# Biases by VectorE in the first batch, and VectorE's mask, slope and long additions in another form in the later ones

## The diff under test

In the first batch the bias of the gate and those of the experts' second layers are no longer added by TensorE, as a matrix product with a row of ones, but by VectorE: the gate's while it copies the logits from PSUM, an expert's with four operations on x ahead of the wait for its product. Their tiles are loaded into all 128 partitions for that. (The gate's bias is added so in every batch; the experts' by VectorE in the first alone.) In later batches the mask is made in 16 operations of 128 columns instead of one of 2048; ScalarE writes the slope times the score, and VectorE takes the larger of that and the score that it forms from PSUM; two additions on x are made in eight operations of 64 columns each instead of one of 512. TensorE's wait after the scores' step is for the masks and no longer for ScalarE's copies, as the PSUM tile is read longer.

```diff
-        b2_sb = sb("b2_sb", [1, E * D])
-        gb_sb = sb("gb_sb", [1, E])
+        b2_sb = sb("b2_sb", [P, E * D])
+        gb_sb = sb("gb_sb", [P, E])
...
# PE, gates
-                    mm(o, xT[:, t * P:(t + 1) * P], gw_sb[:, :], start=True, stop=False)
-                    last = mm(o, ones[:, :], gb_sb[:, :], start=False, stop=True)
+                    last = mm(o, xT[:, t * P:(t + 1) * P], gw_sb[:, :], start=True, stop=True)
# PE, down
-                        mm(o, hid[:, (HC * e + c) % 4, t * P:(t + 1) * P], w2_sb[:, e, c, :],
-                           start=(c == 0), stop=False)
-                    last = mm(o, ones[:, :], b2_sb[:, e * D:(e + 1) * D], start=False, stop=True)
+                        last = mm(o, hid[:, (HC * e + c) % 4, t * P:(t + 1) * P], w2_sb[:, e, c, :],
+                                  start=(c == 0), stop=first and c == HC - 1)
+                    if not first:
+                        last = mm(o, ones[:, :], b2_sb[0:1, e * D:(e + 1) * D], start=False, stop=True)
# PE, late
-                    pe.wait_ge(z_ready, NT * (2 * f + int(step == GRAPH1) + 1))
+                    pe.wait_ge(masked, NT * (2 * f + int(step == GRAPH1) + 1))
# ACT, pair_scores
-                    A(att[:, t, :], src_ps[:, :], ACT.Identity, bias=hx[:, t, D + 1:D + 2])\
-                        .then_inc(z_ready, 1)
+                    if first:
+                        A(att[:, t, :], src_ps[:, :], ACT.Identity, bias=hx[:, t, D + 1:D + 2]).then_inc(z_ready, 1)
+                    else:
+                        A(att[:, t, :], src_ps[:, :], ACT.Identity, bias=hx[:, t, D:D + 1], scale=SLOPE)\
+                            .then_inc(z_ready, 1)
# DVE
+            def pieces(first, width):
+                if first:
+                    return [(slice(0, NT), slice(0, D))]
+                return [(t, slice(w, w + width)) for t in range(NT) for w in range(0, D, width)]
# DVE, mask_pairs
-                c = mark(V.tensor_scalar(neg[:, :, :], adj_sb[:, :, :], 0.0, -NEG_BIG if g else NEG_BIG,
-                                         ALU.is_equal if g else ALU.is_le, ALU.mult))
+                for t in range(NT):
+                    for j in range(1 if first else NT):
+                        w = slice(0, N) if first else slice(j * P, (j + 1) * P)
+                        c = mark(V.tensor_scalar(neg[:, t, w], adj_sb[:, t, w], 0.0, -NEG_BIG if g else NEG_BIG,
+                                                 ALU.is_equal if g else ALU.is_le, ALU.mult))
...
+                    dve.wait_ge(z_ready, NT * (2 * f + g + 1))
+                    for t in range(NT):
+                        cs.append(mark(V.scalar_tensor_tensor(att[:, t, :], src_ps[:, :], hx[:, t, D + 1:D + 2],
+                                                              att[:, t, :], ALU.add, ALU.max)))
# DVE, received
-                after(mark(V.scalar_tensor_tensor(xn[:, :, :], xn[:, :, :], 0.0, xb[:, :, :], ALU.max, ALU.add)))
+                if not first:
+                    dve.wait_ge(elu_in, 2 * f + g + 1)
+                for t, w in pieces(first, 64):
+                    c = mark(V.scalar_tensor_tensor(xn[:, t, w], xn[:, t, w], 0.0, xb[:, t, w], ALU.max, ALU.add))
+                after(c)
# DVE, elu
-                after(mark(V.scalar_tensor_tensor(xb[:, :, :], ex[:, :, :], -1.0, xn[:, :, :], ALU.add, ALU.add)))
+                for t, w in pieces(first, 64):
+                    c = mark(V.scalar_tensor_tensor(xb[:, t, w], ex[:, t, w], -1.0, xn[:, t, w], ALU.add, ALU.add))
+                after(c)
# DVE, choose
-                V.tensor_copy(logits[:, :, :], gate_ps[:, 0:NT * E].rearrange("p (a b) -> p a b", b=E))\
+                V.tensor_tensor(logits[:, :, :], gate_ps[:, 0:NT * E].rearrange("p (a b) -> p a b", b=E),
+                                gb_sb[:, :].unsqueeze(1).to_broadcast([P, NT, E]), ALU.add)\
# DVE, add_expert
+                if first:
+                    for t in range(NT):
+                        c = mark(V.scalar_tensor_tensor(
+                            xb[:, t, :], b2_sb[:, e * D:(e + 1) * D], gate[:, t, e:e + 1],
+                            xb[:, t, :], ALU.mult, ALU.add))
+                    after(c)
+                    dve.sem_inc(turn_dve, 1)
```

More of the change, by code:

```diff
@@ L197, in program @@
         weight_loads = [
-            (wpkT_sb, wpkT), (keysT_sb, keysT), (gw_sb[:, :], gate_w), (gb_sb[:, :], gate_b),
-            (b1_sb[:, :, :], b1), (b2_sb[:, :], b2), (w1_sb[:, :, :], w1), (w2_sb[:, :, :, :], w2),
+            (wpkT_sb, wpkT), (keysT_sb, keysT), (gw_sb[:, :], gate_w), (gb_sb[:, :], gate_b.broadcast_to([P, E])),
+            (b1_sb[:, :, :], b1), (b2_sb[:, :], b2.broadcast_to([P, E * D])), (w1_sb[:, :, :], w1), (w2_sb[:, :, :, :], w2),
             (wq_sb[:, :], wq), (wo_sb[:, :], wo),
@@ L386, in up, with down @@
                        start=True, stop=True).then_inc(up_ready, 1)
-            def down(f, e):
+            def down(f, e, first):
                 pe.wait_ge(gelu_done, HC * (E * f + e + 1))
@@ L394, in down, with early @@
                     for c in range(HC):
-                        mm(o, hid[:, (HC * e + c) % 4, t * P:(t + 1) * P], w2_sb[:, e, c, :],
-                           start=(c == 0), stop=False)
-                    last = mm(o, ones[:, :], b2_sb[:, e * D:(e + 1) * D], start=False, stop=True)
+                        last = mm(o, hid[:, (HC * e + c) % 4, t * P:(t + 1) * P], w2_sb[:, e, c, :],
+                                  start=(c == 0), stop=first and c == HC - 1)
+                    if not first:
+                        last = mm(o, ones[:, :], b2_sb[0:1, e * D:(e + 1) * D], start=False, stop=True)
                 last.then_inc(down_ready, 1)
-            def early(f, step):
+            def early(f, step, first=False):
                 if step in (GRAPH0, GRAPH1):
@@ L407, in early @@
                 if UP + 1 <= step <= UP + E:
-                    down(f, step - UP - 1)
+                    down(f, step - UP - 1, first)
             def late(f, step, attention_next):
@@ L530, in _ @@
             for step in range(STEPS):
-                early(0, step)
+                early(0, step, True)
                 if step == GATE:
@@ L580, in copy_xT, with pair_scores @@
                 A(xT[:, :], tr_ps[:, :], ACT.Copy).then_inc(xT_ready, 1)
-            def pair_scores(f, g):
+            def pair_scores(f, g, first):
                 act.wait_ge(hx_ready, 2 * f + g + 1)
@@ L619, in early @@
                 if step in (GRAPH0, GRAPH1):
-                    pair_scores(f, int(step == GRAPH1))
+                    pair_scores(f, int(step == GRAPH1), first)
                 if UP <= step < UP + E:
@@ L750, in graph_scores @@
                 for g in range(2):
-                    V.tensor_copy(wx[:, g, D:D + 2], bank[7][:, 2 * g:2 * g + 2])
+                    V.tensor_scalar(wx[:, g, D:D + 1], bank[7][:, 2 * g + 1:2 * g + 2], SLOPE, None, ALU.mult)
+                    V.tensor_copy(wx[:, g, D + 1:D + 2], bank[7][:, 2 * g + 1:2 * g + 2])
                     last = V.tensor_copy(wsrc[:, g, :], bank[7][:, 2 * g:2 * g + 1].to_broadcast([P, P]))
@@ L783, in normalise, with mask_pairs @@
                 last.then_inc(xn_ready, 1)
-            def mask_pairs(f, g):
+            def pieces(first, width):
+                if first:
+                    return [(slice(0, NT), slice(0, D))]
+                return [(t, slice(w, w + width)) for t in range(NT) for w in range(0, D, width)]
+            def mask_pairs(f, g, first):
                 if g == 0:
                     dve.wait_ge(adj_in, 16 * (f + 1))
-                c = mark(V.tensor_scalar(neg[:, :, :], adj_sb[:, :, :], 0.0, -NEG_BIG if g else NEG_BIG,
-                                         ALU.is_equal if g else ALU.is_le, ALU.mult))
-                cs = []
[L793 to L796, removed]
+                for t in range(NT):
[3 more added lines that the diff above has]
+                                                 ALU.is_equal if g else ALU.is_le, ALU.mult))
+                cs = []
+                if first:
+                    for t in range(NT):
+                        dve.wait_ge(z_ready, NT * (2 * f + g) + t + 1)
+                        cs.append(mark(V.scalar_tensor_tensor(att[:, t, :], att[:, t, :], SLOPE, att[:, t, :],
+                                                              ALU.mult, ALU.max)))
+                else:
+                    dve.wait_ge(z_ready, NT * (2 * f + g + 1))
+                    for t in range(NT):
+                        cs.append(mark(V.scalar_tensor_tensor(att[:, t, :], src_ps[:, :], hx[:, t, D + 1:D + 2],
+                                                              att[:, t, :], ALU.add, ALU.max)))
                 if g == 0:
@@ L826, in right_side, with received @@
                     V.memset(hx[:, :, D:D + 1], 1.0).then_inc(rhs_ready, 1)
-            def received(f, g):
+            def received(f, g, first):
```

(32 more changed lines are left out.)

## What the kernel has to compute

```python
x = x + _L0_gnn_ref(_layernorm(x), adj, W, a)
    # e = leaky_relu(s1[:, :, None] + s2[:, None, :], 0.2); att = where(adj > 0, e, -9e15)
    # softmax(att, axis=1); einsum('bij,bjo->bio', att, h); elu
x = x + _L0_ffn_ref(_layernorm(x), Wg, bg, W1, b1, W2, b2)
    # gate_scores = x @ Wg + bg; the top 2 of 8 experts; y = gelu(x @ W1 + b1) @ W2 + b2
    # out = sum of y over the chosen experts
x = x + _L1_gnn_ref(_layernorm(x), adj, W, a)
    # e = where(adj != 0, exp(-leaky_relu(s + d, 0.2)), 0); (e @ Hh) / rowsum; elu
x = x + _L1_ffn_ref(_layernorm(x), Wq_pk, pk_keys, Wq, keys_table, values_table, Wo)
    # for each of 8 heads: 16 row numbers by product keys, a weighted sum of those
    # rows of keys_table and values_table, causal attention, @ Wo
```

## Baseline

| What | Value |
|---|---|
| Profiled execution: its own time, its span | 10269.66 us, 10267.9 us |
| Busy: PE, DVE, ACT, POOL | 7364.3 us, 5564.4 us, 4097.5 us, 7658.0 us |
| Chain that ended last, by engine | POOL 67%, issue 23%, PE 5%, DVE 3% |
| One indirect DMA on POOL: shortest, median, longest | 942, 946, 1892 ns |
| First and last start of an indirect DMA | 136.0 us, 10249.6 us |
| POOL's waits for DVE; for PE | 138.8 us in 17 times, the longest 133.9 us; 4.3 us in 14 times |
| Indirect DMAs over 1.1 us from 8929 to 9580 us | four: 1.63, 1.89, 1.47, 1.23 us, started at 9070.78, 9498.96, 9522.39, 9531.67 us |
| DVE when these four started | mask L790 (twice), additions L850 and L854 |

### Profiler output for the unedited kernel

How to read it: one execution, slowest core, us unless ns; L and a number is a source line. 1 busy time by engine, 2 the same in 40 slices (tenths; PEclk the granted TensorE clock), 3 DMA queues, 4 the chain that set the end, 5 groups by cost and what they waited for, 6 DMA issues and landing times.

```text
span 10267.9 us, 163257 instructions
## 1 busy us (share of the span) xinstructions
PE 7364.3 (72%) x29040; PEld 5620.2 (55%) x29040; DVE 5564.4 (54%) x23827; ACT 4097.5 (40%) x12195; POOL 7658.0 (75%) x8075
## 2 busy tenths in 40 slices
PE   6777767777677776767767677676776767777666
PEld 4555555555555555555555555555555555555544
DVE  5555555555555555555555555555555555555543
ACT  3433444344344443434444344443443444334323
POOL 3777777777777777777777777777777777777777
PEclk8888889888888888988888888898888888888888
DMA  2334333333333333343333333333333333333333
GB/s 77 107 107 114 107 113 108 107 113 107 113 108 108 112 107 114 108 113 107 107 113 108 114 107 107 114 108 113 107 107 113 108 113 107 107 114 108 108 107 102
DMA packets 447971, 1114.81 MB, mean 109 GB/s; under 512 B 146851, under 2 KB 180003, under 8 KB 446532
## 3 DMA queue, kind: packets, MB, share of 16 engines
q0 software_dynamic: 387120, 1057.61, 36.2%
q1 hardware_dynamic: 59796, 46.36, 1.6%
HBM read 1099.19 MB, written 4.19 MB: 107 GB/s over the span
## 4 chain that ended last, share of the span: by engine, by line
POOL 67%; issue 23%; PE 5%; DVE 3%; POOLq 1%; ACT 1%; DMA 0%; SPq 0%; DVEq 0%; ACTq 0%
POOL rows L309 67%; PE bank L455 2%; PE bank L468 0%; PE bank L395 0%; DMA rows<-table,row_i 0%; PE bank L385 0%; PE bank L397 0%; POOLq L306 0%; PE bank L366 0%; DVE pick L960 0%; DVE pick L963 0%; DVE row_f L966 0%; PE bank L427 0%; PE bank L437 0%; PE bank L471 0%
## 5 line engine op out<-in xcount | busy, mean ns | idle before, releaser
L309 POOL DMA_INDIRECT rows<-table,row_i x8065 | 7656.7, 949 | 2591.7 <-issue 2448.7
L455 PE MATMUL bank<-rows,diag 128*128 128x256 f32 x16384 | 4501.7, 440 | 1612.6 <-DMA rows<-table,row_i 1605.2
L455 PEld LDWEIGHTS bank<-rows,diag 128*128 128x128 f32 x16384 | 3655.7, 226 | 2425.4 <-issue 1616.3
L652 ACT ACTIVATE diag<-ident,wgt 128x128 f32<-128x128 f32 x8192 | 2441.3, 389 | 3.4 <-DVE wgt L981 3.4
L658 ACT ACTIVATE kv<-bank 128x256 f32<-128x256 f32 x512 | 195.6, 382 | 4451.7 <-PE bank L455 4451.7
L918 DVE MAX8 half<-bank 128x8 f32<-128x128 f32 x1024 | 255.8, 290 | 2007.7 <-PE bank L437 1994.5
L960 DVE TENSOR_TENSOR pick<-bank,pos 128x864 f32<-128x864 f32 x512 | 541.4, 1057 | 17.6
L963 DVE TENSOR_TENSOR pick<-pick,bank 128x864 f32<-128x864 f32 x512 | 539.4, 1054 | 17.7
L966 DVE TENSOR_REDUCE row_f<-pick 128x16 f32<-128x864 f32 x512 | 539.1, 1053 | 17.7
L468 PE MATMUL bank<-kT,qT 128*128 128x128 f32 (+3 forms) x1024 | 424.7, 500 | 172.3 <-DVE kT L999 172.3
L665 ACT ACTIVATE prob<-bank,nrow 128x128 f32<-128x128 f32 (+3 forms) x512 | 269.8, 527 | 648.5 <-DVE nrow L987 648.5
(11 more groups left out here) (132 smaller groups left out, 7944.5 us busy)
## 6 DMA issues: line engine op xcount, KB each, us to landing
rows<-table SPq DMA_DIRECT2D x16256, 1.0 KB
rows<-table,row_i POOLq DMA_INDIRECT x8065
adj_sb<-adjT SPq DMA_DIRECT2D x16, 1024.0 KB, 6.1
xb<-x_in SPq DMA_DIRECT2D x16, 256.0 KB, 6.6
out<-yb SPq DMA_DIRECT2D x15, 256.0 KB, 2.8
w_sb<-w SPq DMA_DIRECT2D x2, 1024.0 KB
rows<-wpkT SPq DMA_DIRECT2D x1, 512.0 KB
rows<-keysT SPq DMA_DIRECT2D x1, 512.0 KB
```

The source lines that it names most:

```text
L309: pool.indirect_dma_start(rows[:, GROUP * ring + k, :], None, table, bass.IndirectOffsetOnAxis(ap=row_i[:, par, t, GROUP * g + k:GROUP * g ...
L455: last = mm(kv_ps[:, 0:2 * D], diag[:, t % 2, k, :], rows[:, slot, :], start=(k == 0), stop=(k == TOPK - 1))
L652: last = A(diag[:, t % 2, k, :], ident[:, :], ACT.Copy, scale=wgt[:, par, t, k:k + 1])
```

## Expected

The prediction took GpSimd's indirect gathers to bound the kernel from 136 us to 10249.6 us. It summed 10268.9 - 23 (pieces) - 13.5 (first batch) = 10232 us, range 10222 to 10250.

## Timing with the edit

The kernel needs nearly the same time, 0.25% less.

After the change the kernel takes 10245.26 us (median of 13 runs, 10238.1 to 10247.14) against 10270.15 us before (13 runs, 10264.98 to 10272.77): ratio 0.9975, 95% interval 0.9967 to 0.9984. The time is inside the forecast range, but it is not made up as the forecast said.

A forecast was written before the change was run, and what follows sets the result against it.

The forecast's parts named there:

- the first batch: Ahead of the first gather: 32 bias matmuls of 0.42 us on TensorE go, 13 us, plus about half a microsecond for the gate.
- the pieces: Later batches: mask and additions on x in short operations let the gathers through, giving back about 23 of 27 us.
- What bounds the kernel: From 136 us to 10249.6 us: GpSimd's 8065 indirect gathers, 7656.7 us, with almost no wait for another engine.
- VectorE's added work hides: First batch: the 1.1 us of added VectorE work hide where VectorE idles 4.68 us before the expert's addition.
- The gate: First batch: moving the gate's bias off TensorE saves about half a microsecond.
- three statements: Later batches: the whole mask holds a gather, 128-column pieces seldom; the long additions on x hold too; slope with PSUM brings little.
- the slope from PSUM: Later batches: reading PSUM for the slope brings little, since its long form cost nothing where a gather was hit.
- strongest way to slower: Later batches: 16 mask pieces hold a gather as one 4 us block; 30 masks cost 96 us more, about 10351; slower 0.04.

## Looking back

### Why the prediction was right in its total and wrong in its parts

The main cause of the measured 24.9 us (10270.15 to 10245.26) is the first batch, ahead of the first gather: that gather starts at 115.0 instead of 136.0 us, and the kernel before with the first batch's biases moved and nothing else gained 20.7 us on its own. The change of mask, slope and additions on x gave 2.9 us between the first gather and the last, which is no more than two kernels with the same later batches differed by in their holds (3.4 us). The forecast had put about 13.5 us to the first batch and about 23 to the pieces. The two errors, 7.5 too little and 20 too much, partly cancel, so a total 13 us too low still lay inside the range; that it did is luck.

What bounds the kernel: the gathers, one after the other, with no room between them. That was right. After the first gather GpSimd waited for VectorE and TensorE for 9.2 us in all before the change and for 6.4 us after it.

The first batch: that TensorE sets its pace, and that VectorE's added work hides, was right but for the last expert. For six of the eight VectorE still waits 1.20 us for the product; the last one's product ended at 72.22 us, and VectorE, busy with the added work, came to it at 72.92. The size was off. From the experts' first product to the end of the last addition on x the kernel before took 51.2 us and the kernel after 33.1. The forecast priced a bias by the gap from its start to the next product's, 0.42 us. But the products beside it were slow too: with a one-row product after each pair, the pair took 0.64 us; in an unbroken row it takes 0.445. A tile went from 1.06 to 0.445 us, so a bias cost 0.61, and an expert 5.93 us instead of 3.50. With the same bias as a product over 128 rows a tile took 0.67 us, so it is the one-row form, and not just a third product, that was dear. The granted clock is 1.00 (2.4 GHz) over these experts in either kernel (54 to 92 us before, 50 to 72 us after), so it has no part in that. The gate, at a granted clock of 0.50 (1.2 GHz), gave 2.4 us instead of half a us: from its first product to the experts' first it took 4.63 us (39.00 to 43.63), and takes 2.25 (38.74 to 40.99). "Changing tiling mode (not just tile) drains the TensorE", says the Trainium skill, TensorEngine Tiling (Array Packing), section Key Properties; a drain on either side of the one-row product would look as measured, and no run here shows which mode it runs in.

The pieces: a gather is held for as long as it takes more than the median's 946 ns, and these holds are what the forecast wanted to save in the later batches. Two of its three statements on them held. The mask whole holds a gather, and in pieces seldom (20.3 to 3.1 us); the additions on x in pieces of 64 columns lose 1.5 us instead of 8.5. The third, that the slope from PSUM "brings little, since its long form cost nothing where it was hit", failed, and it is the step that cost the 20 us. The long form cost nothing because a gather that has been held comes out in step with VectorE: its 1.25 us from one to the next is twice an addition's 0.60 and the 0.045 us by which VectorE's next operation then starts later, so that each gather starts as an operation of VectorE does. In the kernel before, the mask's hold set that step, slope and additions followed without a pause, and every gather that started within the row of four additions of the mask in the second graph attention started within 0.01 us of one of the four operations and lost nothing. In the kernel after, the slope reads PSUM and holds no gather for 2.7 us; the gathers run on at their own pace and meet the additions of the mask out of step (13 of 15 start 0.14 to 0.94 us into the row). Those 15 gathers, one in each later batch, are held there by 0.2 to 2.0 us each and 20.3 us in all, 11 of them to the end of the row, where before there were none. With the slope back in SBUF and the rest of the change in place those 20.3 us were gone, while 8.5 appeared at the slope and two long holds, 6.4 us, beside it; with the mask whole and the slope from PSUM there were both, 19.7 at the mask and 20.8 at the additions. So the loss comes with the slope from PSUM, not with the mask's pieces.

The forecast's strongest way to slower, pieces back to back that hold a gather as one block, came about for the mask in three of the 30 rows of pieces only, which held a gather to their end, some 1.0 us each and nearly all of the 3.1 us; the rows took 2.25 to 2.64 us, not the 4 of the forecast. For the additions of the mask it is the rule: with the additions of the mask in 16 pieces of 128 columns they held gathers for 33.8 us, up to 2.8 each, instead of 20.3 in four of 512. A memset of 0.06 us between the four long additions cut their 20.3 us to 3.1, and the kernel took 10226.1 us with 10270.55 for the one before beside it. For the additions of the mask, what decides is therefore that VectorE starts them with nothing else between, and not how long one of them is. That is no rule for every row: with the slope back in SBUF its four operations, with nothing between them either, let 27 gathers in as the running one ended.

The hold itself is the one that the Trainium skill describes under SBUF — State Buffer, section Who interferes with whom: a VectorE instruction with two SBUF inputs contends with a GpSimd instruction that reads SBUF, one in a 2-port mode with any, and whoever comes second is blocked until the first finishes. The trace agrees on who is held: slope, additions on x and additions of the mask, with their inputs in SBUF, hold a gather, and the slope with one of its inputs in PSUM holds none. On how long it differs: here gathers were held past the instruction that ran, to the end of four (up to 1.97 us) or of sixteen (up to 2.81 us), and the measurement decides.

What stays open: why a row of additions mostly takes the port again ahead of the waiting gather and sometimes lets it in (two gathers that started 933 and 938 ns into the row were held 1.42 and 0.21 us), why the pieces of the mask and the slope mostly let it in, and why all gathers were some 3 ns longer in the run with the mask whole.

### What to carry to other kernels

Where GpSimd's gathers set the pace, look at every run of VectorE operations that read two SBUF tensors, and at where the gathers stand to it, before changing any one of them: a part that costs nothing may do so only because the part ahead of it has set the step. Where such a row holds a gather to its end, try something short between its operations: here that took the additions of the mask from 20.3 to 3.1 us, and cutting them into pieces took them to 33.8, though pieces did help the mask and the additions on x. Count the long gathers by the operation that ends them. Price a small matrix product by the distance between its neighbours with it and without it, not by its own gap; a one-row product among full ones cost 0.61 us where a full-height one cost 0.22.

### What was not expected of the hardware

In these kernels a gather is held at two moments, some 0.13 us and some 0.82 us after its start; what is left after a hold is 0.82 or 0.12 us. The second is seen in a gather that had begun ahead of a mask, in the timeline of the kernel before:

```profile
648.14 1.51 POOL L309 DMA_INDIRECT rows<-table,row_i  x1 [0.30 <-issue]
648.32 1.22 DVE L790 TENSOR_SCALAR neg<-adj_sb 128x2048 f32<-128x2048 int32 x1
```

The mask ends at 649.54 and the gather at 649.65. Of the 30 holds by the mask 20 are of the first kind and 10 of the second. Among those that could be put to an operation, additions and slope, with two SBUF inputs, have only the first kind; the second appears with the mask and with the minimum of 128x512 (L849), which read one SBUF tensor and take 0.6 and 0.9 ns a column where the additions take 1.3. That fits the same section of the Trainium skill's SBUF — State Buffer: a second input only takes the shared read interface, a 2-port mode the pair. That the mask and the minimum run in such a mode is inferred from their time a column, and no run here shows it. And VectorE waits as well: where a gather asks at the seam of two additions the next one starts some 45 ns later (the four took 2.57 us with the gathers in step and 2.48 with one held).
